# Attention with the scores four tiles ahead and the gated output split between ScalarE and GpSimd

**Profiler page.** How to read it: one execution, slowest core, us unless ns; L and a number is a source line. 1 busy time by engine, 2 the same in 40 slices (tenths; PEclk the granted TensorE clock), 3 DMA queues, 4 the chain that set the end, 5 groups by cost and what they waited for, 6 DMA issues and landing times. The chain is left out here.

```text
span 1630.8 us, 27131 instructions
## 1 busy us (share of the span) xinstructions
PE 1241.2 (76%) x9889; PEld 860.5 (53%) x9890; DVE 1032.7 (63%) x2224; ACT 792.1 (49%) x1488; POOL 848.9 (52%) x1010
## 2 busy tenths in 40 slices
PE   4774679997459997445999968689997874889894
PEld 4422545554449995334555535445555643555653
DVE  5799759997441111344899958788886488434421
ACT  2487447776535453144676656556665440222220
POOL 5200246664335554651556568456665344588875
PEclk9796779999669998776899979989999696999997
DMA  2000000000138883110000000000000003244442
GB/s 101 7 0 0 1 3 2 2 2 5 41 114 239 233 228 94 39 31 9 1 2 2 2 16 1 3 1 2 2 2 2 10 33 144 61 98 98 97 88 24
DMA packets 51798, 74.98 MB, mean 46 GB/s; under 512 B 8169, under 2 KB 31602, under 8 KB 51282
## 3 DMA queue, kind: packets, MB, share of 16 engines
q1 hardware_dynamic: 35858, 55.01, 10.5%
q0 software_dynamic: 15808, 18.24, 6.7%
HBM read 57.09 MB, written 16.12 MB: 45 GB/s over the span
## 5 line engine op out<-in xcount | busy, mean ns | idle before, releaser
L1603 PE MATMUL ps<-topk_up_sb,topk_wu 128*128 128x512 f32 x256 | 118.1, 606 | 4.4 <-DVE sb_xnT L1723 3.7
L519 POOL TENSOR_TENSOR l3x_prob<-l3x_prob,l3x_rden 128x1232 f32<-128x1232 f32 x32 | 71.9, 2247 | 78.7 <-DVE l3x_rden L652 78.7
L1504 ACT ACTIVATE topk_ga<-ps 128x512 f32<-128x512 f32 x64 | 38.2, 599 | 151.1 <-PE ps L1603 147.3
L519 POOL TENSOR_TENSOR l2x_prob<-l2x_prob,l2x_rden 128x1232 f32<-128x1232 f32 x32 | 71.9, 2247 | 74.9 <-DVE l2x_rden L652 74.9
L1427 POOL DMA_INDIRECT out<-topk_shared,l3f_route_slots x64 | 100.1, 1565 | 17.5 <-issue 17.4
L613 ACT ACTIVATE l3x_pt<-ps 77x512 f32<-77x512 f32 x128 | 72.4, 590 | 71.9 <-PE ps L563 71.9
L1723 DVE TENSOR_TENSOR sb_xnT<-topk_ga,ps 128x512 f32<-128x512 f32 x64 | 43.9, 687 | 97.3 <-ACT topk_ga L1504 93.6
L519 POOL TENSOR_TENSOR l1x_prob<-l1x_prob,l1x_rden 128x1232 f32<-128x1232 f32 x32 | 71.9, 2248 | 61.1 <-DVE l1x_rden L652 61.1
L2082 DVE TENSOR_TENSOR l1f_g_y<-ps,l1f_g_wd 128x256 f32<-128x256 f32 x39 | 16.5, 424 | 135.8 <-PE ps L2025 125.6
L207 POOL TENSOR_SCALAR sb_stage<-sb_x,l0f_rstd,l0f_shift 128x128 f32<-128x128 f32 x48 | 24.4, 520 | 146.3 <-DVE l0f_shift L194 146.1
L613 ACT ACTIVATE l2x_pt<-ps 77x512 f32<-77x512 f32 x128 | 72.5, 590 | 55.3 <-PE ps L563 55.3
(11 more groups left out here) (494 smaller groups left out, 3545.1 us busy)
## 6 DMA issues: line engine op xcount, KB each, us to landing
l1f_g_wd<-l1f_W SPq DMA_DIRECT2D x39, 322.0 KB
l1f_g_wu<-l1f_W SPq DMA_DIRECT2D x39, 256.0 KB
topk_wu<-l3f_W SPq DMA_DIRECT2D x16, 512.0 KB
l1f_y_rows<-l1f_g_y SPq DMA_DIRECT2D x39, 128.0 KB
topk_wd<-l3f_W SPq DMA_DIRECT2D x16, 256.0 KB
l3f_rows<-l3f_route_own_rows SPq DMA_DIRECT2D x1, 2304.0 KB, 8.0
sb_x<-x SPq DMA_DIRECT2D x1, 2048.0 KB
l1f_rows<-l1f_route_own_rows SPq DMA_DIRECT2D x1, 2048.0 KB
```

The source lines that it names most:

```text
L519: pool.tensor_tensor(prob[n % 4][:], prob[n % 4][:], rden[n % 2][:].unsqueeze(2).broadcast_to([P, HEADS, KEYS]), ALU.mult).then_inc(normed, 1)
L1504: sc.activation(gx[c % 2][:], ps[:, 2 * (c % 2), :], ACT.Gelu).then_inc(x_acted, 1)
L1603: ins = pe.matmul(ps[:, 2 * (c % 2) + i, :], wu[g % W][:, (i * CX + c) * P:(i * CX + c + 1) * P], xgT[g % 2][:], start=True, stop=True)
```

**Old kernel.**

| | value |
|---|---|
| profiled execution, time / span | 1632.54 us / 1630.8 us |
| granted TensorE clock, mean of the span | 0.885 |
| l2x, 790 to 930 us (140 us): TensorE matmul busy | 126.46 us |
| same, VectorE / ScalarE / GpSimd busy | 133.43 / 97.52 / 82.11 us |
| same, granted clock | 1.00 |
| l3x, 1078 to 1230 us (152 us): TensorE / VectorE busy | 139.15 / 132.47 us |
| same, ScalarE / GpSimd busy | 93.71 / 91.59 us |
| l1x, 273 to 366 us (93 us): TensorE / VectorE busy | 83.98 / 91.04 us |
| one gated addition by VectorE (L659) | 340 ns |
| one copy of the heads by ScalarE (L622) | 260 ns |
| one addition of the bias by GpSimd (L523) | 454 ns |

**Computes.**

```python
# x: (32, 128, 128), ctx: (32, 77, 128)
q, k, v = projections of layernorm(x) and of ctx, split into 16 heads of 8
attn = softmax(q @ k.T * 8 ** -0.5)         # L3: masked with mask (32, 128, 77)
o = (attn @ v) joined over the heads
x = x + tanh(g_xattn[i]) * (o @ Wo.T + bo)  # L2 has no bo
```

**Change tried.** The scores are made four tiles ahead, and on TensorE they stand before the last weighing round instead of after it. On VectorE each tile's sums and inverse follow the shift of the next tile. The output's product is multiplied by the gate by ScalarE, into a new SBUF buffer `gated` (two of them), between its second and third turned copies; GpSimd adds that buffer to `x`. The output's PSUM bank is free again when ScalarE has copied it. GpSimd divides after its additions instead of before.

```diff
-    AHEAD = 3
+    AHEAD = 4
...
+        out_kept = s.one("out_kept")
...
-        vpad = t["Vpad"]
+        vpad, gated = t["Vpad"], sbs("gated", [P, D], 2)
...
         def _(pool):
...
+            def add(n):
+                pool.wait_ge(out_kept, n + 1)
+                if bias_out:
+                    pool.wait_ge(biased, n + 1)
+                xb = t["x"][:, n * P:(n + 1) * P]
+                pool.tensor_tensor(xb, xb, gated[n % 2][:], ALU.add).then_inc(residual, 1)
...
                 if 0 <= it + 1 < NT:
                     values(it + 1)
-                if it + AHEAD - 1 < NT:
-                    divide(it + AHEAD - 1)
+                if it >= 1:
+                    add(it - 1)
                 if bias_out and it >= 0:
                     bias(it)
+                if 0 <= it + AHEAD - 2 < NT:
+                    divide(it + AHEAD - 2)
+            add(NT - 1)
...
             def output(n):
                 pe.wait_ge(heads_kept, n + 1)
                 if n >= 1:
-                    pe.wait_ge(residual, n)
+                    pe.wait_ge(out_kept, n)
...
                 weigh(n, 2)
-                weigh(n, 3)
                 if n + AHEAD < NT:
                     score(n + AHEAD)
+                weigh(n, 3)
...
+            def keep_out(n):
+                sc.wait_ge(out_made, n + 1)
+                if n >= 2:
+                    sc.wait_ge(residual, n - 1)
+                sc.activation(gated[n % 2][:], OUT, ACT.Copy, scale=t["gate"][:, gate_at:gate_at + 1]).then_inc(out_kept, 1)
+
             def keep_turned(n):
...
                 for r in range(HG):
+                    if r == 2 and n >= 1:
+                        keep_out(n - 1)
...
+            keep_out(NT - 1)
...
-            def add(n):
-                v.wait_ge(out_made, n + 1)
-                if bias_out:
-                    v.wait_ge(biased, n + 1)
-                xb = t["x"][:, n * P:(n + 1) * P]
-                v.scalar_tensor_tensor(xb, OUT, t["gate"][:, gate_at:gate_at + 1], xb, ALU.mult, ALU.add).then_inc(residual, 1)
...
-            for n in range(AHEAD - 1):
+            shift(0)
+            for n in range(1, AHEAD - 1):
                 shift(n)
-                total(n)
+                total(n - 1)
             for n in range(NT):
                 if n + AHEAD - 1 < NT:
                     shift(n + AHEAD - 1)
-                if n >= 1:
-                    add(n - 1)
                 if n >= 2:
                     spread(n - 2)
-                if n + AHEAD - 1 < NT:
-                    total(n + AHEAD - 1)
+                if n + AHEAD - 2 < NT:
+                    total(n + AHEAD - 2)
                 if n >= 2:
                     joined(n - 2)
-            add(NT - 1)
```

**Forecast.** The prediction took VectorE to bound the first two attentions and TensorE the masked one. Gains of some 8.5, 8.5 and 9.5 us, put at about 27 us in sum, gave 1607.5 us, range 1598 to 1619.

**Outcome.** The edit saved 1.6% of the run time.

The changed kernel takes 1606.82 us (median of 4 runs, 1603.42 to 1610.21), the kernel before 1633.17 us (4 runs, 1630.1 to 1634.69). The ratio is 0.9841, 95% interval [0.9808, 0.9874]: faster by 26 us. The profiled execution of the changed kernel took 1609.98 us, with a span of 1608.2 us.

A forecast was written before the change was run, and what follows sets the result against it.

The forecast's parts named there:

- VectorE sets the pace: Second attention: VectorE bounds the old turn of 5.23 us, its only idle time a 0.15 us wait for ScalarE's exponentials.
- The turn lands near 4.85, both engines close together: Second attention: VectorE's turn falls from 5.23 to 4.82 us, TensorE's is about 4.8, so both land near 4.85.
- TensorE's 4.8: Second attention: TensorE's own turn, put at about 4.8 us once the scores fill its 0.33 us idle before the last weighing.
- Summing a turn behind removes a wait worth 0.15: Second attention, VectorE: later sums no longer wait for ScalarE's exponentials, saving 0.15 us a turn.
- The gain of the masked attention, 9.5 us: Masked attention, paced by TensorE: filling its gap saves 0.43 us over 26 turns, 11.2, less 1.5, some 9.5 us.
- where 4 were counted: Start of each attention: one more score and shift before the first turn costs about 4 us a stage.
- 8.5 us each: First and second attention: 26 turns of 0.38 us give 9.9, less 4, plus 2.5, some 8.5 us in each.
- where 2 were counted: Second attention's start: early waits for exponentials, 3.49 us in its first turn, become waits for TensorE; only 2 us given back.
- The strongest way to a slower kernel: ScalarE's late gated copy delays its third turned copy and TensorE; turn stays 5.25 us, about 1645 us; slower given 0.04.

**Why the prediction was right in its sum and wrong in its first step.**

In this part a turn is the time from one tile to the next, and the fill is the time from an attention's first scores to its first turning over of weights on TensorE. ScalarE copies what was turned over ("turned copy", four per tile), and TensorE weighs the values with each copy.

**The main cause of the gain** is a shorter turn: 4.84 us instead of 5.23 in the first two attentions and 5.47 instead of 5.87 in the masked one. It comes from TensorE making the next scores while ScalarE finishes the last turned copy, and it is had only together with the sums a turn behind. With the last weighing put back ahead of the scores the changed kernel took 1643.58 us, with turns of 5.23 us again; with the sums alone put back into the turn of their shift it took 1643.65 us. Each is some 37 us above the changed kernel's 1606.82 and slower than the kernel before (ratios 1.0076 and 1.0078). The new order of TensorE alone, put into the kernel before, gave a ratio of 0.9991 [0.9965, 1.0016].

**"VectorE sets the pace": wrong.** The prediction took VectorE as the bound of the old turn, since its only idle time was 0.15 us in 5.23. Relieved of the addition and of that wait, but with TensorE's old order, it simply waited 0.39 us a turn for scores and the turn stayed at 5.23. The old turn was the round trip of TensorE and ScalarE: turning, copy, weighing, scores, next turning. TensorE's and ScalarE's rows of the kernel before, from the timeline of its second attention, show it when they are followed round:

```profile
863.52 0.59 ACT L613 ACTIVATE l2x_pt<-ps 77x512 f32<-77x512 f32 x1 [0.35 <-PE ps L563]
...
864.52 0.80 PE L553 MATMUL ps<-l2x_kblk,sb_xnT 32*128 32x308 f32 x8
...
865.25 1.10 PE L563 MATMUL ps<-sb_ident,l2x_prob 128*77 128x128 f32 x8
...
866.01 1.07 ACT L613 ACTIVATE l2x_pt<-ps 77x512 f32<-77x512 f32 x2 [0.53 <-PE ps L563]
```

The last turned copy (863.52) ends at 864.11, the last weighing follows at 864.16, then the scores, the next turning and its first copy. All waits of TensorE's matmuls there were for ScalarE's copies, and none for VectorE.

**"The turn lands near 4.85, both engines close together": right in the number, partly by luck.** It is 4.84 us. The prediction reached 4.82 us by subtracting from VectorE's turn, which was not the bound, and it gave no working for TensorE's 4.8. VectorE's own work is less than it thought: with the addition back on VectorE the turn is 4.98 us without a wait, so without its 0.26 us it is some 4.72. The term too small was the wait of 0.15 us: from the statistics to the sums it was 0.43 us before (864.39 to 864.82) and is 0.21 there (847.53 to 847.74), since without the wait the sums start before the record of the statistics ends. So in the changed kernel VectorE has some 0.1 us to spare, and TensorE with its copies sets the 4.84. Taking the 0.26 us from VectorE brought 0.14 us a turn, some 5.7 us over the three attentions; the new order and the late sums brought the other 0.25.

**"Summing a turn behind removes a wait worth 0.15": wrong as mechanism.** The wait for exponentials closes a loop over two turns: last turned copy, exponential, sums, row maxima, shift, scores, turning, copy. With the scores made early and the sums in the old place the waits were 1.00 and 0 us in alternate turns, mean turn 5.33 us, 0.49 above the changed kernel's.

**The gain of the masked attention, 9.5 us: too large.** Its turns gained 12.7 us, but its fill grew by 6.2 us, where 4 were counted: 6.5 us net. Each early score there also carries the mask's products, at a granted clock of 0.50 over that fill. The first two attentions were put too low, 8.5 us each; they gave 14.7 - 4.4 = 10.3 and 15.2 - 4.5 = 10.7. The term that was mis-sized is the start: in the second attention the first two turns took 14.65 us before and take 10.42 now, 4.2 us given back where 2 were counted. The early waits of VectorE for exponentials are gone there, and TensorE is at its upper level 3.6 us after its first turning, where that took 12.2 us before. With the last weighing put back ahead of the scores those two turns took 11.30 us, so most of that term comes from the late sums and the fourth tile and not from the new order. The errors cancel, and that is luck: 27.5 us by the traces, 27 forecast, 26.4 measured. (The forecast's three gains add up to 26.5, and its 183.4 us for the masked attention are 183.5 by the rows; neither matters.)

**The strongest way to a slower kernel did not come.** It was that the gated copy comes late and holds up ScalarE's third turned copy, and with it TensorE. The gated copy takes 0.36 us of ScalarE's time between its turned copies, and the next copy still stands idle 0.46 us, waiting for TensorE. The Trainium skill, "ScalarE: Activation LUTs", section "What ACT_TABLE_LOAD costs", says that an activation with a per-partition pointer operand is some 93 ns longer than one with immediate operands. The trace agrees: 0.36 us with the gate as scale, 0.26 us for the copy of the heads, of the same size.

**What the longer fill pays for.** With the scores three tiles ahead and all else of the change kept, the kernel took 1730.48 us: the turning then waits for its own tile's division, 1.56 us in one turn and 2.06 us in another. What the fourth tile does here is to make room for the sums a turn behind; the fourth tile without the late sums and the new order was not run.

**What to carry to other kernels.**

A nearly full engine is not yet the one that sets the turn: follow the order of one engine's queue through a whole turn, and see whether its waits lead back to itself through another engine. When two such loops are of nearly the same length (here 5.23 us through the copies, 5.33 through the exponentials), breaking one alone can show nothing or a loss (here ratios of 0.9991, 1.0076 and 1.0078), and a single small change must be judged together with its partner. Work that needs nothing from the engine being waited for is best put in front of the wait, as the scores were here.

**What the runs showed of the hardware that was not expected.**

- A loop over two turns shows as alternating turns with a wait in every other one. With the new order of TensorE alone they were 4.98 and 5.67 us, so a mean wait of 0.3 us hides one of 0.58.
- Idle time of TensorE can cost twice. With the scores three ahead the second attention ran at a granted clock of 0.76, and at its lower level eight transposes took 1.99 us where the upper level gives 1.10; its turns were 6.9 us, where those of the first attention, at 0.95, were 6.2. TensorE's waits for the division were 1.56 and 2.06 us in two turns of the second attention, and at most 1.0 us from 300 to 344 us in the first, where the clock stayed at 1.00. That the longer waits are what lowers the clock fits these rows and is not shown by a run. The Trainium skill, "TensorE: Matmul & The Clock Gate", section "What's actually happening", says that the throttled clock is the default and that activity releases it. The trace of the changed kernel agrees: from 755 to 770 us, in the second attention's fill, TensorE was busy 5.50 of 15 us at a clock of 0.50, and from 790 to 900 us 105.98 of 110 us at 1.00.
- The releaser that the profile names can be an operation that merely ends at the same time. With the new order of TensorE alone and a third key block, "0.77 us for the key block" was a wait for the shift, and the third block changed nothing: ratio 1.0006 [0.998, 1.0032].
- The stretch behind the masked attention, which no edit touched, took 376.2 to 384.4 us over eight profiled executions, and 256 matmuls in it had means of 606 to 635 ns: such differences bound what a single execution of this program can show.
